# A graph-network kernel: edge indices loaded as 96 rows, one row and a rest, and GpSimd's masks ahead of its first gathers

## The diff under test

The three loads of 97 rows (`src`, `dst`, `dst` shifted by one) become a load of 96 rows and one of a single row each; the load of the last, short row stays. The tile before (`prv_t`) has loads of 96 rows and stays. The counts that VectorE waits for follow. GpSimd makes all masks before its first gather, and the fill of `fill_ye` goes behind its sixteenth. `EVEN` is 96, `FULL` 97, `TQ` 98, `ROW` 256.

```diff
--- before.py
+++ after.py
@@ -273,8 +273,16 @@
 
             FULL = E // (2 * P)
             TAIL = E - FULL * 2 * P
+            EVEN = FULL // 16 * 16
             TAIL_ROW = FULL // 32 * 32
-            assert FULL == TQ - 1 and 0 < TAIL < 2 * P - 1
+            assert FULL == TQ - 1 and EVEN == FULL - 1 and TAIL_ROW <= EVEN and 0 < TAIL < 2 * P - 1
+            ROW = 2 * P
+
+            def load_edges(eng, to, frm, at, landed):
+
+                eng.dma_start(to[0:EVEN, :], rows(frm[at:EVEN * ROW + at])).then_inc(landed, 16)
+                eng.dma_start(to[EVEN:FULL, :], rows(frm[EVEN * ROW + at:FULL * ROW + at])).then_inc(landed, 16)
+                eng.dma_start(to[FULL:TQ, 0:TAIL - at], line(frm[FULL * ROW + at:E])).then_inc(landed, 16)
 
             def store_degrees(eng, k):
 
@@ -285,11 +293,9 @@
                 @block.sync
                 def _(sp):
                     sp.wait_ge(tails_ok, 2)
-                    sp.dma_start(dst_t[0:FULL, :], rows(dst[0:FULL * 2 * P])).then_inc(dst_in, 16)
-                    sp.dma_start(dst_t[FULL:TQ, 0:TAIL], line(dst[FULL * 2 * P:E])).then_inc(dst_in, 16)
+                    load_edges(sp, dst_t, dst, 0, dst_in)
                     sp.wait_ge(tails_ok, 3)
-                    sp.dma_start(nxt_t[0:FULL, :], rows(dst[1:FULL * 2 * P + 1])).then_inc(dst_in, 16)
-                    sp.dma_start(nxt_t[FULL:TQ, 0:TAIL - 1], line(dst[FULL * 2 * P + 1:E])).then_inc(dst_in, 16)
+                    load_edges(sp, nxt_t, dst, 1, dst_in)
                     sp.dma_start(be1_bc[:, :], bcast(be1)).then_inc(be1_in, 16)
                     with nc.allow_non_contiguous_dma(reason="small columns"):
                         for to, frm in first_weights:
@@ -322,6 +328,28 @@
                     pool.memset(tile_nxt[:, :, :], 1)
                     pool.memset(before_nxt[:, :, :], 1)
                     pool.memset(before_t[:, :, :], 0).then_inc(g_step, 1)
+                    pool.memset(part_is[:, :], 1.0).then_inc(g_step, 1)
+                    pool.wait_ge(g_step, PARTS_SET)
+                    pool.affine_select(out=part_is[:, :], in_=part_is[:, :], compare_op=ALU.is_ge, fill=0.0,
+                                       base=0, pattern=[[-2 * TG, 3]], channel_multiplier=1
+                                       ).then_inc(g_step, 1)
+                    pool.wait_ge(g_step, PARTS_CUT)
+                    pool.affine_select(out=part_is[:, :], in_=part_is[:, :], compare_op=ALU.is_ge, fill=0.0,
+                                       base=2 * TG - 1, pattern=[[2 * TG, 3]], channel_multiplier=-1
+                                       ).then_inc(g_step, 1)
+                    pool.memset(diff[:, :, P:P + 1], P / 2.0)
+                    pool.memset(row_sign[:, :], -1.0)
+                    pool.memset(row_half[:, :], 0.5).then_inc(g_step, 1)
+                    pool.wait_ge(g_step, HEADS_SET)
+                    pool.affine_select(out=diff[:, :, P], in_=diff[:, :, P], compare_op=ALU.not_equal,
+                                       fill=TQ * P - P / 2.0, base=-TQ, pattern=[[2 * P, 2]],
+                                       channel_multiplier=1).then_inc(g_step, 1)
+                    pool.affine_select(out=row_sign[:, :], in_=row_sign[:, :], compare_op=ALU.not_equal,
+                                       fill=0.0, base=-TQ, pattern=[[0, 1]], channel_multiplier=1)
+                    pool.affine_select(out=row_half[:, :], in_=row_half[:, :], compare_op=ALU.not_equal,
+                                       fill=1.0, base=-TQ, pattern=[[0, 1]], channel_multiplier=1
+                                       ).then_inc(g_step, 1)
+                    pool.memset(ones[:, :], 1.0)
                     pool.wait_ge(idx_ok, 1)
                     for b in range(NB):
                         for j in range(TG):
@@ -329,36 +357,12 @@
                             pool.indirect_dma_start(xg_a[b][:, j, :], None, x[:, :],
                                                     bass.IndirectOffsetOnAxis(ap=src_idx[:, at:at + 1], axis=0)
                                                     ).then_inc(gat_a[b], 16)
-                        if b == 0:
-                            pool.memset(part_is[:, :], 1.0).then_inc(g_step, 1)
-                            pool.wait_ge(g_step, PARTS_SET)
-                            pool.affine_select(out=part_is[:, :], in_=part_is[:, :], compare_op=ALU.is_ge, fill=0.0,
-                                               base=0, pattern=[[-2 * TG, 3]], channel_multiplier=1
-                                               ).then_inc(g_step, 1)
-                            pool.wait_ge(g_step, PARTS_CUT)
-                            pool.affine_select(out=part_is[:, :], in_=part_is[:, :], compare_op=ALU.is_ge, fill=0.0,
-                                               base=2 * TG - 1, pattern=[[2 * TG, 3]], channel_multiplier=-1
-                                               ).then_inc(g_step, 1)
-                            pool.memset(diff[:, :, P:P + 1], P / 2.0)
-                            pool.memset(row_sign[:, :], -1.0)
-                            pool.memset(row_half[:, :], 0.5).then_inc(g_step, 1)
-                            pool.wait_ge(g_step, HEADS_SET)
-                            pool.affine_select(out=diff[:, :, P], in_=diff[:, :, P], compare_op=ALU.not_equal,
-                                               fill=TQ * P - P / 2.0, base=-TQ, pattern=[[2 * P, 2]],
-                                               channel_multiplier=1).then_inc(g_step, 1)
-                            pool.affine_select(out=row_sign[:, :], in_=row_sign[:, :], compare_op=ALU.not_equal,
-                                               fill=0.0, base=-TQ, pattern=[[0, 1]], channel_multiplier=1)
-                            pool.affine_select(out=row_half[:, :], in_=row_half[:, :], compare_op=ALU.not_equal,
-                                               fill=1.0, base=-TQ, pattern=[[0, 1]], channel_multiplier=1
-                                               ).then_inc(g_step, 1)
-                            pool.memset(ones[:, :], 1.0)
-                            pool.memset(fill_ye[:, :, D:YW], 0.0)
+                    pool.memset(fill_ye[:, :, D:YW], 0.0)
 
                 @block.scalar
                 def _(act):
                     act.wait_ge(tails_ok, 1)
-                    act.dma_start(src_t[0:FULL, :], rows(src[0:FULL * 2 * P])).then_inc(src_in, 16)
-                    act.dma_start(src_t[FULL:TQ, 0:TAIL], line(src[FULL * 2 * P:E])).then_inc(src_in, 16)
+                    load_edges(act, src_t, src, 0, src_in)
                     act.wait_ge(tails_ok, 4)
                     act.dma_start(prv_t[1:FULL, :], rows(dst[2 * P - 1:FULL * 2 * P - 1])).then_inc(dst_in, 16)
                     act.dma_start(prv_t[0:1, 1:2 * P], line(dst[0:2 * P - 1])).then_inc(dst_in, 16)
@@ -440,14 +444,14 @@
                     dve.memset(prv_t[TAIL_ROW:TQ, :], N)
                     dve.memset(prv_t[0:1, 0:1], -1).then_inc(tails_ok, 1)
 
-                    dve.wait_ge(src_in, 32)
+                    dve.wait_ge(src_in, 16 * 3)
                     dve.tensor_copy(src_f[:, :], src_t[:, :]).then_inc(src_f_ok, 1)
                     dve.wait_ge(pe_step, SRC_TURNED)
                     for j in range(2):
                         last = dve.tensor_copy(src_idx[:, j:TILES:2], ps_i[j][:, 0:TQ])
                     last.then_inc(idx_ok, 1)
 
-                    dve.wait_ge(dst_in, 16 * 7)
+                    dve.wait_ge(dst_in, 16 * 9)
                     dve.tensor_copy(dst_f[:, :], dst_t[:, :])
                     step(dve.tensor_tensor(again_p[:, :], dst_t[:, :], prv_t[:, :], ALU.is_equal))
                     dve.tensor_copy(same_u[:, :], again_p[:, :]).then_inc(same_ok, 1)
```

## The program it belongs to

```python
def L0(x0, src, dst):                       # 50000 x 128
    x_t = scatter_mean((x0 @ W1 + b1)[src], dst)   # sum over edges / clip(degree, 1)
    x = relu(layer_norm(x_t, g1, be1))
    x_t = scatter_mean((x @ W2 + b2)[src], dst)
    x = relu(layer_norm(x + x_t, g2, be2))
    return x @ Wo + bo + x0

def L1(x, dst, edge_attr, u):
    e = scatter_mean(edge_attr, dst)
    h = concat([x, e, u[0] for every node], axis=1) @ V1 + c1
    h = batch_norm_over_nodes(h, gamma, beta)
    return relu(h) @ V2 + c2

x = layernorm(x + L0(x, src, dst))
out = layernorm(x + L1(x, dst, edge_attr_96, u))
```

## The kernel as it stood

| | |
|---|---|
| time, median of 3 | 1588.4 us (1588.0 to 1588.41) |
| the profiled execution's own time | 1591.06 us |
| its span | 1589.3 us |
| busy: PE, DVE, ACT, POOL | 1287.1, 1264.9, 1111.9, 704.1 us |
| prologue, 0 to 40.30 us: PE, DVE, ACT, POOL busy | 3.58, 22.46, 1.94, 21.27 us |
| 60 to 650 us: PE, DVE, ACT, POOL busy | 436.82, 435.02, 383.30, 430.65 us |
| 760 to 1589 us: PE, DVE, ACT, POOL busy | 751.13, 723.65, 658.66, 154.78 us |
| DMA share and rate, 0 to 40.30 us | 0.31, 84 GB/s |

### Profiler output for the unedited kernel

The page is one execution under the profiler, slowest core; times in us unless marked ns, Lnnn a source line. Parts: engine busy times, 40 slices in busy tenths (PEclk is TensorE's granted clock), DMA queues, the critical chain, the costliest instruction groups (busy, mean ns, idle before and its releaser), DMA issues. The chain is left out here.

```text
span 1589.3 us, 36764 instructions
## 1 busy us (share of the span) xinstructions
PE 1287.1 (81%) x8875; PEld 1173.2 (74%) x8875; DVE 1264.9 (80%) x4841; ACT 1111.9 (70%) x3108; POOL 704.1 (44%) x693
## 2 busy tenths in 40 slices
PE   0677677377777777877738888899999999999998
PEld 0555455367777777766627666799999999999997
DVE  5788888466766767766549999889999999999997
ACT  0565555377777777744529999868787888878887
POOL 5777777467777777777710000012212222221221
PEclk9855655588888888887759999999999999999999
DMA  3899988444444444433159999744444445445441
GB/s 85 293 328 320 306 307 308 133 130 136 136 134 133 139 132 136 134 115 113 68 223 355 348 342 345 283 145 170 181 177 176 172 177 185 167 181 177 176 173 55
DMA packets 187587, 309.82 MB, mean 195 GB/s; under 512 B 50796, under 2 KB 119118, under 8 KB 184572
## 3 DMA queue, kind: packets, MB, share of 16 engines
q1 hardware_dynamic: 152835, 239.29, 43.8%
q0 software_dynamic: 21952, 43.39, 9.0%
q10 hardware_dynamic: 12749, 26.56, 4.4%
HBM read 207.81 MB, written 106.36 MB: 198 GB/s over the span
## 5 line engine op out<-in xcount | busy, mean ns | idle before, releaser
L1552 POOL TENSOR_TENSOR hb_d<-F_d,c_bc 128x640 f32<-128x640 f32 (+1 forms) x79 | 121.6, 1539 | 645.3 <-DVE F_d L1667 645.3
L581 POOL DMA_INDIRECT xg_b<-x_by_slot,idx_b x196 | 187.5, 956 | 85.3 <-issue 63.3
L1612 ACT ACTIVATE aH_d<-psH_d,bn_shift,bn_scale 128x320 f32<-128x320 f32 x314 | 181.5, 613 | 60.7 <-ACT o_d L1635 37.7
L593 POOL DMA_INDIRECT y_e_by_node<-ye_b,pidx_b x196 | 195.6, 998 | 63.0 <-issue 61.5
L1470 PE MATMUL psO_d<-H_c 128*128 128x225 f32 (+1 forms) x782 | 171.2, 366 | 43.8 <-ACT H_c L1439 43.8
L581 POOL DMA_INDIRECT xg_a<-in_x,idx_a x180 | 178.2, 990 | 61.0 <-issue 48.5
L1470 PEld LDWEIGHTS psO_d<-H_c 128*128 128x128 f32 (+1 forms) x782 | 143.7, 191 | 71.1 <-ACT H_c L1439 69.7
L1593 PE MATMUL psO_d<-v,aH_d 128*128 128x128 f32 x1564 | 193.8, 279 | 1.1 <-ACT aH_d L1612 1.1
L1593 PEld LDWEIGHTS psO_d<-v,aH_d 128*128 128x128 f32 x1564 | 189.0, 191 | 1.6 <-issue 1.2
L1635 ACT ACTIVATE o_d<-v_d,nmr_d,r_d 128x128 f32<-128x128 f32 x391 | 159.3, 482 | 40.6 <-DVE nmr_d L1709 40.6
L1439 ACT ACTIVATE H_c<-H_c,h_s,h_r 128x128 f32<-128x128 f32 x391 | 158.6, 481 | 0.0
(11 more groups left out here) (236 smaller groups left out, 3749.5 us busy)
## 6 DMA issues: line engine op xcount, KB each, us to landing
y_e_by_node<-fill_ye SPq DMA_DIRECT2D x23, 1904.0 KB
F_c<-y_e_by_node SPq DMA_DIRECT2D x78, 560.0 KB, 4.5
F_d<-y_e_by_node SPq DMA_DIRECT2D x78, 560.0 KB, 3.8
xb_c<-in_x SPq DMA_DIRECT2D x78, 320.0 KB, 3.3
xb_d<-in_x SPq DMA_DIRECT2D x78, 320.0 KB, 2.8
out<-o_d ACTq DMA_DIRECT2D x78, 320.0 KB, 2.2
x_by_slot<-x_a SPq DMA_DIRECT2D x49, 256.0 KB, 3.3
x1r_b<-x_by_slot SPq DMA_DIRECT2D x49, 256.0 KB
```

The source lines that it names most:

```text
L581: pool.indirect_dma_start(rows[b][:, j, :], None, table, bass.IndirectOffsetOnAxis(ap=idx[b][:, j:j + 1], axis=0)).then_inc(gat[b], 16)
L593: pool.indirect_dma_start(table, bass.IndirectOffsetOnAxis(ap=idx[b][:, j:j + 1], axis=0), rows[b][:, j, :], None, bounds_check=top, oob_i ...
L1552: pool.tensor_tensor(hb[b][0:pr, 0:rr, :], Fd[b][0:pr, 0:rr, 0:D], bc(c2_bc[0:pr, :], pr, rr), ALU.add).then_inc(hb_done, 1)
L1612: act.activation(aH[b % 2][:, k, cols], psH[k][:, 0:w], ACT.Relu, bias=bn_shift[:, k:k + 1], scale=bn_scale[:, k:k + 1]).then_inc(a_done, 1)
```

## Timing with the edit

Run time went down by 0.61%.

The kernel after the change takes 1581.26 us (median of 6 runs, 1576.62 to 1582.73), the kernel before on the same chip 1588.41 us (1588.0 to 1592.31). The ratio on record is 0.9939, with a 95% interval of 0.9924 to 0.9953: faster by 0.6%, some 9.7 us. The two medians by themselves are 7.15 us apart, a quotient of 0.9955, at the edge of that interval; how the ratio is formed the record does not say. So the gain in time is known only as 7 to 12 us. The profiled execution took 1581.84 us, with a span of 1580.1 us, against 1589.3 us before.

What follows compares the result with a forecast made beforehand. The prologue, 40 us of 1588, was taken as bound by the edge-index loads, then VectorE. `dst` 9.5 us earlier less 1.5 us taken back gives 8 us; forecast 1580.6 us, range 1577.6 to 1584.8 us.

Steps and rivals of the forecast that it cites:

- the stated sum: Prologue: `dst` 9.5 us earlier, less 1.5 us taken back, so stage A starts and ends 8 us earlier.
- Three transfers of 97 rows go one behind another through a narrow path: Prologue loads: 97 KB tiles pass at 23 to 25 GB/s, 4 us each, three in 12 us; 96-row loads go in bursts.
- `src` at about 5.5 us, `dst` at about 8 us: Prologue arrivals with 96 rows: first gather moves from 12.25 to about 7 us, `dst` comes 9.5 us earlier.
- Taken back: 1.5 us for weights and reloads: Prologue: 1.5 us deducted, since VectorE's constants may wait for the first weights and ScalarE's edge reloads may stay slow.
- The masks are off the path: Prologue, GpSimd: the masks fit into its wait of 9.11 us before the gathers.
- GpSimd ends ahead of VectorE: End of prologue: GpSimd's sixteen gathers and the fill end by about 29 us, ahead of VectorE.
- Stage A moves by what the prologue gives, the later stages with it: Stage A, set by GpSimd's gathers of 993 ns, starts and ends 8 us earlier; later stages shift, unchanged inside.

## Looking back

### Why the prediction was right

The main cause of the gain: a load of 97 rows went over a narrow path, one of 96 rows does not. `src`, `dst` and `dst` shifted by one, 97 KB each, passed at 23 to 25 GB/s in all and reached VectorE at 10.5 and 17.5 us; with 96 rows split off VectorE takes them at 4.0 and 5.5 us. With the loads changed alone the kernel took 1582.72 us against 1591.46 us, a ratio of 0.9951 (0.9933 to 0.9968); with GpSimd's masks and fill moved alone it took 1591.49 us. In the trace of the whole change VectorE's chain of the prologue ended 11.05 us earlier, stage A began 10.65 us earlier, and the kernel takes 1581.26 us against 1588.41 us in the medians, with a ratio of 0.9939 (0.9924 to 0.9953). 1580.6 us was predicted; the stated sum, 8 us off 1588.4, gives 1580.4 us.

- **Three transfers of 97 rows go one behind another through a narrow path.** The narrow path is right, and more can be said than was predicted. With 89 rows instead of 96 split off the plateau of 23 to 25 GB/s stays and `dst` arrives at 16.9 us; with 94 rows it arrives at 11.4 us; with 96 rows it is there by 5.5 us. On the plateau the 16 DMA engines are busy for a mean share of 0.07, with 97 and with 89 rows: that is about one engine of 16. The Trainium skill, page "DMA: Bandwidth & Descriptors", section "Why a DMA increments its semaphore by 16 and not by 1", has the rule: a transfer goes over the largest number of engines up to 16 that divides the outermost dimension of both its sides. 97 and 89 are prime, 94 is 2 times 47, 96 is 6 times 16, so by that rule one, one, two and sixteen engines; the order of the arrival times agrees, and so does the share of 0.07. For 94 and 96 rows the number of engines was not read. "One behind another" is less sure: the load of `src` was issued first, at 1.25 us, and VectorE got it only at 10.5 us, about the time that two such tiles need at 24 GB/s. That looks as if `src` and `dst` shared the path; it was not followed up.
- **`src` at about 5.5 us, `dst` at about 8 us.** Too careful: 4.0 and 5.5 us. `dst` was not even waited for: VectorE came to it at 5.47 us, straight from the indices of `src`; the gain at `dst` was 12.05 us, not 9.5 us.
- **Taken back: 1.5 us for weights and reloads.** About the right size, for the most part from another cause. VectorE's chain from `dst` to its last step took 23.68 us instead of 22.68 us, and 0.4 us more were lost between its end and stage A's start. VectorE waited 0.44 us for a column of weights. ScalarE's reloads of the edges took 8.9 instead of 7.8 us but were over 10.9 us earlier, and VectorE never waited for them. What was not in the sum is the largest piece: a VectorE step took 1.15 us instead of 0.30 us beside GpSimd's fill, which now stands behind the gathers.
- **The masks are off the path.** True of the old loads: masks and fill moved alone gave a ratio of 1.0001 (0.9988 to 1.0014). Not true of the new ones. With the loads alone GpSimd's last gather ended at 29.6 and 30.8 us and stage A started at 32.2 and 33.3 us, 2.3 and 3.5 us later than after the whole change. The prediction's "GpSimd ends ahead of VectorE" overlooked that, where GpSimd was last, the prologue ended only 2.55 to 2.57 us after the last gather; a run in which GpSimd waited for a step of VectorE before its first gather showed 2.57 us again. After the change this would be 29.3 us, half a microsecond before stage A's start. Whether GpSimd's fill, which ended at 28.20 us, has a part in that half microsecond is open: in the other traces with VectorE last, stage A began 0.28 to 0.31 us after VectorE's end, here 0.68 us. In the time, the ratio with the loads alone, 0.9951 (0.9933 to 0.9968), and that of the whole change cannot be told apart.
- **Stage A moves by what the prologue gives, the later stages with it.** Right up to the first gather of stage B, 10.6 us earlier; the last one comes 11.6 us earlier, and where that 1 us came from was not followed. Then 2.8 us were lost in the trace, 54.4 instead of 51.6 us to the node passes. All but 0.1 us of it is one wait of GpSimd for TensorE ahead of the last scatters, 6.26 us instead of 3.57 us. It need not come from the change: with the loads alone two executions of one kernel took 54.4 and 50.8 us for this stretch, with waits of 6.15 and 2.43 us. TensorE's mean granted clock was 0.62 and 0.68 of full speed in these two, but 0.60 in the 51.6 us of the kernel before, so that the mean clock does not order the lengths. With the 1 us gained earlier, and 0.4 us gained in the node passes, this is why a stage A that starts 10.65 us earlier shows as 9.2 us in the pair of spans. The spread of the times, 6 us over six executions after the change and 7 us over nineteen of the kernel before, is not explained: over those nineteen the mean clock of the execution and its time do not go together (correlation 0.06).

So the mechanism was right, and that the sum came out to within 1 us of the median is in part luck: the prologue gave 10.65 us where 8 were stated, and only 7.15 us of it show in the medians. A median of six runs moves by as much by itself: the kernel before took 1588.41 us beside the change and 1591.46 us (19 runs) beside the experiments. Whether the place of the low clock stretches causes the lost 2.8 us was not tried.

### What to carry to other kernels

Look at the row count of every DMA that something early waits for: 96 rows were fast here, 94 slower, 97 and 89 slowest, so it is the divisor that counts and not the size. A tile of 97 KB at 24 GB/s takes 4 us, and the loads of two queues, SyncE's and ScalarE's, passed at 24 GB/s together. A flat rate with a DMA share of 0.07, one engine of 16, is the sign. When the critical engine has become faster, ask at once how near the next one is: moving masks and fill was worth nothing with the old loads, and 2.3 and 3.5 us of the prologue with the new ones in two traces.

### What the runs showed of the hardware

- GpSimd's last gather and the end of its block: with GpSimd last, the other engines started 2.57, 2.55 and 2.57 us after the end of the gather's record in three traces; with VectorE last they started 0.28 to 0.68 us after its last instruction. What GpSimd does in these 2.6 us the trace doesn't show.
- A memory fill on GpSimd can hold up a VectorE step: a 99x256 step took 1.15 us instead of 0.30 us beside the fill of 1.48 us, a 98x256 cast 1.52 us instead of 0.29 us beside the fill of 1.46 us. Both began inside the fill and ended 0.14 to 0.15 us after it. A VectorE step with two inputs inside the same fill kept its 0.43 us. The Trainium skill, page "SBUF — State Buffer", section "SBUF: two separate sides", describes a port pair that GpSimd shares with VectorE steps in a two-port mode, and that whichever starts first holds for its whole instruction. The rows agree with it; in which mode the two slow steps ran the trace doesn't show.
- A DMA issue was held up when the loads before it were narrow: one tail load of 0.7 KB kept SyncE's queue for 6.62 us before, 0.26 us after the change; behind loads of 89 rows the next issue took 5.43 us, behind loads of 94 rows 1.19 us.
